# Stages of a fused graph-attention network: lags in slots in place of period boundaries, one shared PSUM bank, four row buffers

## The chip, the cores and the metric

The kernel runs on one core of one Trainium2 chip. Its five engines are TensorE (PE; its weight loads are shown as PEld), VectorE (DVE), ScalarE (ACT), GpSimd (POOL) and SyncE (SP), each with an instruction queue of its own, and they meet only at semaphores. The metric is the device time of one execution in microseconds, as a median over runs.

## The reference, cut to what matters

The input is `x` (16 batches, 512 tokens, 128 channels) and a 0/1 matrix `adj` (16, 512, 512). Four residual layers follow each other; nothing couples one batch with another.

```python
x = x + graph_attention_0(layernorm(x), adj)   # 8 heads of 16, masked where adj is 0
x = x + product_key_attention(layernorm(x))    # 8 heads of 128, below
x = x + graph_attention_1(layernorm(x), adj)   # 8 heads of 16, scores + adj * w_edge[head]
x = x + feed_forward(layernorm(x))             # 30 steps in a row, below
```

The second layer finds its keys and values for each token and head:

```python
sim = einsum(two query halves, two sets of 128 keys)        # 2 x 128 scores
scores, idx = top_k(sim, 16)                                # for each half
final, where = top_k(all sums of one score of each half, 16)
k = sum_j softmax(final)[j] * keys_table[row_j]             # 16 gathered rows of 128
v = sum_j softmax(final)[j] * values_table[row_j]
out = causal_softmax(q k^T) v, over the tokens;  out @ Wo
```

The fourth is a scan that can't be cut: `h += 0.01*tanh(h)`, `h *= sigmoid(h)`, a layernorm with weights and a 128x128 product, 30 times, with all 512 tokens of a batch at once.

## The kernel before, in words

A batch is 4 tiles of 128 tokens (`TILES`), and the unit of work of the three attention layers is one tile and one head: 32 units (`SLOTS`) a batch. The program is a software pipeline. Its stages are A (first attention), T (top-k search and row numbers of the second layer), W (gathered rows, scaled and summed on TensorE), C (causal attention of the second layer), B (third layer) and F (one of the 30 steps of the scan). In a **period** of 32 **slots** each active stage works on a batch of its own: A on batch p-1, T on p-2, C on p-3, B on p-4, F on p-5 (`LAG`). There are 20 periods: in the first only A runs, in the last only F. W runs two slots behind T (`sums`, lines L471 and L473, wait for rows that were searched two slots earlier).

Within a slot the order of the work on each engine is written out by hand in `slot` of that engine. TensorE: scores of A and B (L448, L449), query of C (L489), search product of T (L491), scores of C (L498), half of the sums of W, transposes of the probabilities (L379), products with the values (L458), C's product (L525), the other half of the sums, output product (L542). ScalarE: masked queries (L620), `wqs` (L641), the first tanh of F (L645), the copies of the last slot's sums to `KT` and `VV` (L569, L570), eight of the sixteen diagonal matrices `dg` (L633), then the exponentials (L625), copies of transposes (L629) and the rest. VectorE: F's first update (L841), the row maxima (L837), B's edge term (L848), the search (from L854 on), the grid of candidates, F's normalisation, the row numbers (L970) and the weights (L972) at the end. Each waits for the others by semaphores that count slots. So a slot is a chain over three engines, and a slot of one engine starts when its slot before is through.

The rows come by GpSimd: `gather` waits until the row numbers are ready and until TensorE has used the buffer (two buffers `G`, `row`, `wt`), then issues 16 indirect DMAs of 128 rows (L351). Gathers of unit m run beside the slots that search m+1 and sum m-1.

Between two periods stands a **boundary**. Each engine ends its period with a drain (L550, L697, L985) and waits for the other two. Then the work that belongs to a whole batch is done: output projections and residual sums of A and B, three layernorms, the transposes and the query, key and value products of the next stages, and the final sum of F. GpSimd has no boundary of its own, but no row numbers are made until the first slot after one is through.

Of the kernel before, what the change touches and what calls it, by code (L numbers as in the profile page):

```python
# [5 lines left out]
P = 128  # L21
NB, S, D = 16, 512, 128
TILES = S // P
H, HD = 8, 16
# [12 lines left out]
NCONST = 9 + H + NC  # L37


def active(stage, period):  # L40
    return 0 <= period - 1 - LAG[stage] < NB


def build(nc, a, out):
# [4 lines left out]
    LAST = NB + 4  # L49

    ctx = ExitStack()
    with ctx:
# [8 lines left out]
        def sem(name):  # L61
            return ctx.enter_context(nc.semaphore(name))

        starts = []

        def slot_sem(name, stage):

            s = sem(name)
            starts.append((s, SLOTS * (1 + LAG[stage])))
            return s  # L70

        def period_sem(name, first):

            s = sem(name)
            if first > 1:
                starts.append((s, first - 1))
            return s

# [5 lines left out]
        hoff = sb("hoff", [P, H])  # L84
# [12 lines left out]

        xin, x0, xa = sb("xin", [P, TILES, D]), sb("x0", [P, TILES, D]), sb("xa", [P, TILES, D])
        xg, xf = sb("xg", [P, TILES, D]), sb("xf", [P, TILES, D])
        xc = sb("xc", [P, TILES, D])  # L100
# [4 lines left out]
        adjt = [[sb(f"adj{g}{i}", [P, S]) for i in range(2)] for g in range(2)]  # L105
# [8 lines left out]

        xtT, xcT = sb("xtT", [P, S]), sb("xcT", [P, S])
# [10 lines left out]
        row = [sb(f"row{i}", [P, TOPK], u32) for i in range(2)]  # L126
        wt = [sb(f"wt{i}", [P, TOPK]) for i in range(2)]
# [6 lines left out]
        wqs, qs, ocT = sb("wqs", [P, P]), sb("qs", [P, P]), sb("ocT", [P, P])  # L134
        oc = qs

# [7 lines left out]
        tokens = lambda t: t[:].rearrange("p (t c) -> p t c", t=TILES)  # L144
        xnC, xnI, xnA = pr
        oTB, oTA, xTC = prT
        xTI = hT
# [8 lines left out]
        psO = [bank[7][:, 0:HD], bank[7][:, HD:2 * HD]]  # L156
        psH = psY = bank[5]
        psw = bank[5][:, 0:128]


        GS = ("A", "B")
        ld_w = sem("weights_loaded")
# [857 lines left out]
```

## Time and profile before

| | us |
|---|---|
| median of 3 runs | 12236.22 |
| lowest and highest | 12227.87, 12240.71 |
| profiled execution (its span, from the first instruction to the last) | 12252.2 |
| busy: PE | 9747.5 (80%) |
| busy: DVE | 8438.7 (69%) |
| busy: POOL | 8049.0 (66%) |
| busy: ACT | 6157.3 (50%) |
| issues of line L351 | 8192 |

No time is given for the profiled execution apart from its span. In a row of a timeline the columns are start, duration, engine, line, operation, output and inputs, and in brackets how long the engine had been idle before and what ended that. Register, branch and issuing instructions do not count as busy, so an engine's busy share isn't the share of time in which it can take no more work.

### The profile page before, as it was taken

The numbers are of one execution on the slowest core, as the hardware profiler recorded it, in microseconds if no ns is written. First come the engines' busy times: TensorE is split into PE (matmuls) and PEld (weight loads), VectorE is DVE, ScalarE is ACT, GpSimd is POOL, SyncE is SP. The second block draws the span as 40 slices with busy tenths as digits, with TensorE's granted clock in tenths as the row PEclk, the third lists the DMA queues.
The fourth block names the chain that finished last, engine by engine and source line by source line (L and its number), as shares of the span: only waits on it lengthen the run. The fifth ranks groups of instructions, "written<-read, shape, count | busy, mean of one in ns | idle before, by whom it ended". The sixth has DMA issues, their size and how long they took to land.

```text
span 12252.2 us, 213747 instructions
## 1 busy us (share of the span) xinstructions
PE 9747.5 (80%) x63293; PEld 8338.6 (68%) x63844; DVE 8438.7 (69%) x40077; ACT 6157.3 (50%) x19541; POOL 8049.0 (66%) x8267
## 2 busy tenths in 40 slices
PE   6567778888888888888888888888888888777764
PEld 3556667777777777777777777777777777666543
DVE  1444455677777777777777777777777777776666
ACT  1333445555555555555555555555555555544432
POOL 0777777777777777777777777777777777775000
PEclk5888888899999999999999999999999989898865
DMA  0333333333333333333333333333333333332000
GB/s 17 98 102 102 104 100 106 98 106 100 106 102 100 105 100 105 99 106 99 106 103 100 105 101 105 97 106 100 106 105 98 105 101 104 100 101 81 3 4 2
DMA packets 433196, 1129.49 MB, mean 92 GB/s; under 512 B 134608, under 2 KB 153552, under 8 KB 432208
## 3 DMA queue, kind: packets, MB, share of 16 engines
q0 software_dynamic: 393216, 1074.27, 30.9%
q1 hardware_dynamic: 39120, 44.84, 1.2%
q8 instruction: 407, 6.67, 0.2%
q14 instruction: 453, 3.71, 0.1%
HBM read 1114.38 MB, written 4.19 MB: 91 GB/s over the span
## 4 chain that ended last, share of the span: by engine, by line
PE 45%; ACT 24%; issue 9%; POOL 8%; DMA 7%; DVE 6%; another core or an unknown queue 0%; PEld 0%; ACTq 0%; SPq 0%; DVEq 0%; PEldq 0%; POOLq 0%
PE bank L471 17%; PE bank L473 15%; ACT dg L633 12%; POOL G L351 8%; DMA G<-in_table,row 7%; ACT prT L629 5%; PE bank L525 4%; PE bank L379 3%; ACT pr L625 3%; ACT hT L671 2%; PE bank L498 1%; PE bank L448 1%; PE bank L458 1%; PE bank L520 1%; ACT sg L645 1%
## 5 line engine op out<-in xcount | busy, mean ns | idle before, releaser
L351 POOL DMA_INDIRECT G<-in_table,row x8192 | 8040.7, 982 | 3209.0 <-issue 2598.0
L471 PE MATMUL bank<-dg,G 128*128 128x128 f32 x16384 | 3646.1, 309 | 1083.0 <-DMA G<-in_table,row 724.9
L471 PEld LDWEIGHTS bank<-dg,G 128*128 128x128 f32 x16384 | 2908.0, 222 | 1263.3 <-DMA G<-in_table,row 693.3
L473 PE MATMUL bank<-G,dg 128*128 128x128 f32 x16384 | 3558.8, 303 | 0.0
L473 PEld LDWEIGHTS bank<-G,dg 128*128 128x128 f32 x16384 | 2887.0, 220 | 0.0
L633 ACT ACTIVATE dg<-ident,wt 128x128 f32<-128x128 f32 x8192 | 2497.9, 399 | 0.0
L629 ACT ACTIVATE prT<-bank 128x512 f32<-128x512 f32 (+3 forms) x1536 | 785.9, 540 | 3107.7 <-PE bank L379 3107.7
L448 PE MATMUL bank<-kT,qz 128*128 128x512 f32 x2048 | 1145.5, 643 | 67.3 <-ACT qz L620 31.1
L837 DVE TENSOR_REDUCE nm<-bank 128x1 f32<-128x512 f32 (+3 forms) x1024 | 597.2, 583 | 817.3 <-remote 754.6
L458 PEld LDWEIGHTS bank<-vv,prT 128*128 128x128 f32 x8192 | 1024.3, 202 | 184.6 <-ACT prT L629 83.8
L458 PE MATMUL bank<-vv,prT 128*128 128x16 f32 (+1 forms) x8192 | 1068.9, 271 | 98.8 <-ACT prT L629 98.8
L379 PE MATMUL bank<-ident,pr 128*128 128x128 f32 x5568 | 859.0, 286 | 240.5 <-ACT pr L625 174.6
L841 DVE SCALAR_TENSOR_TENSOR h<-sg,hh 128x512 f32<-128x512 f32 x480 | 332.6, 693 | 1005.4 <-ACT sg L645 1004.6
L379 PEld LDWEIGHTS bank<-ident,pr 128*128 128x128 f32 x5568 | 690.4, 154 | 330.5 <-ACT pr L625 259.0
L525 PE MATMUL bank<-VV,prT 128*128 (+1 forms) x2560 | 470.4, 321 | 524.7 <-ACT prT L629 524.7
L525 PEld LDWEIGHTS bank<-VV,prT 128*128 128x128 f32 x2560 | 371.1, 214 | 612.3 <-issue 337.6
L687 ACT ACTIVATE ocT<-bank 128x128 f32<-128x128 f32 x512 | 142.2, 278 | 1155.2 <-PE bank L379 1155.2
L933 DVE RECIPROCAL rr<-rs 128x1 f32<-128x1 f32 x1536 | 179.9, 152 | 787.4 <-ACT pr L625 787.1
L625 ACT ACTIVATE pr<-bank,nm 128x512 f32<-128x512 f32 (+3 forms) x1024 | 618.4, 604 | 160.4 <-DVE nm L837 160.4
L520 PE MATMUL bank<-wf,hT 128*128 128x128 f32 x3840 | 581.1, 300 | 20.6 <-ACT hT L671 20.6
L848 DVE SCALAR_TENSOR_TENSOR pr<-adj,we,bank 128x512 f32<-128x512 f32 x512 | 382.5, 747 | 268.0 <-PE bank L449 214.6
L957 DVE SCALAR_TENSOR_TENSOR hh<-bank,ya,bf 128x128 f32<-128x128 f32 x1920 | 538.1, 343 | 29.5 <-PE bank L520 29.4
(153 smaller groups left out, 15439.5 us busy)
## 6 DMA issues: line engine op xcount, KB each, us to landing
G<-in_table,row POOLq DMA_INDIRECT x8192, 2.8
adj<-in_adj SPq DMA_DIRECT2D x128, 256.0 KB, 3.2
xin<-in_x SPq DMA_DIRECT2D x16, 256.0 KB, 4.1
out_y<-xf SPq DMA_DIRECT2D x16, 256.0 KB
wcq<-in_wcq SPq DMA_DIRECT2D x1, 512.0 KB, 4.3
wco<-in_wco SPq DMA_DIRECT2D x1, 512.0 KB, 4.7
G<-in_pkq SPq DMA_DIRECT2D x1, 512.0 KB, 8.2
G<-in_pkk SPq DMA_DIRECT2D x1, 512.0 KB, 10.3
```

The lines of the kernel that those rows point to most:

```text
L351: gp.indirect_dma_start(out=G[s][:, j, :], out_offset=None, in_=a["table"][:, :], in_offset=bass.IndirectOffsetOnAxis(ap=row[s][:, j:j + 1 ...
L379: last = pe.transpose(dst[:, t * P:(t + 1) * P], src[:, t * P:(t + 1) * P], ident[:])
L448: pe.matmul(SC[g][:], qz[g][:], kT[g][:], start=True, stop=False)
L458: last = pe.matmul(psO[g], prT[g][:, kt * P:(kt + 1) * P], vv[g][:, kt, bass.ds(h * HD, HD)], start=kt == 0, stop=kt == TILES - 1)
L471: pe.matmul(psK[s], G[s][:, j, 0:D], dg[s][:, j, :], start=j == 0, stop=j == TOPK - 1, skip_group_check=True)
L473: last = pe.matmul(psV[s], dg[s][:, j, :], G[s][:, j, D:2 * D], start=False, stop=j == TOPK - 1, skip_group_check=True)
L520: last = pe.matmul(psY[:, t * P:(t + 1) * P], hT[:, t * P:(t + 1) * P], wf[:], start=True, stop=True)
L525: last = pe.matmul(psC, prT[2][:, kt * P:(kt + 1) * P], VV[:, bass.ds((cbase + kt * H + h) * P, P)], start=kt == 0, stop=kt == tile)
L625: act.activation(pr[g][:, 0:cols], src, ACT.Exp, bias=nm[g][:], accum_out=rs[g][:]).then_inc(pr_ready[g], 1)
L629: act.activation(prT[g][:, 0:cols], SC[g][:, 0:cols], ACT.Copy).then_inc(ptsb_ready[g], 1)
L633: last = act.activation(dg[s][:, j, :], ident[:], ACT.Copy, scale=wt[s][:, j:j + 1])
L837: dve.tensor_reduce(nm[g][:], src, AX, ALU.max, negate=True).then_inc(nm_ready[g], 1)
```

## The change: what it does

There are no boundaries and no drains. All stages count slots from the start of the program, and each starts a fixed number of slots after A: T 10, W 13, C 14, B 48, F 83 (`LA` to `LF`). The program has 594 slots (`END`). In every slot each engine's `slot` asks for every stage whether a unit falls there.

The work of a batch is cut into pieces of a tile and put inside slots: in each group of eight slots, a tile's output of A is transposed in one (`P_TURN`), projected, added, normalised and transposed back in the next (`P_PROJ`, `P_NORM`); likewise for the inputs of B (`Q_NORM`, `Q_TURN`) and for its output (`R_TURN`, `R_PROJ`). Once a batch, the input is normalised (`I_NORM`), and the query, key and value products for A and for B stand in the first slot of that stage's batch. All of these pass through one PSUM bank (`turn`, bank 6), in an order written down in `turns()`; a producer on TensorE waits until the use before is read out. On VectorE these pieces stand at the head of the slot, ahead of F's first update and of the row maxima.

There are four buffers of rows, row numbers and weights (`GBUF`) in place of two; one set of diagonal matrices and one bank for the sums in place of two; `KT` and `VV` hold one batch in place of two. ScalarE copies the last slot's sums ahead of F's first tanh, and the copy `wqs` is gone. Loops on the engines run over whole periods of 32 slots that are written out.

```diff
-LAG = {"A": 0, "T": 1, "C": 2, "B": 3, "F": 4}
...
+LA, LT, LW, LC, LB, LF = 0, 10, 13, 14, 48, 83
+GBUF = 4
+I_NORM, I_TURN, I_QKV = -5, -4, 0
+P_TURN, P_PROJ, P_NORM = LA + 8, LA + 9, LA + 9
+Q_NORM, Q_TURN, X_KEEP, B_QKV = LC + 9, LC + 9, LC + 16, LB
+R_TURN, R_PROJ = LB + 9, LB + 10
+F_END = LF + ITERS
+END = SLOTS * (NB - 1) + F_END + 1
+FIRST, LAST = 3, NB - 1
+TAIL = (END + SLOTS - 1) // SLOTS
...
+def tiled(n, lag):
+    m = n - lag
+    return (m // SLOTS, m % SLOTS // H) if m % H == 0 and 0 <= m < NB * SLOTS else None
...
+    for n in range(I_TURN, END):
+        use("I_turn", once(n, I_TURN))
+        use("I_k", once(n, I_QKV))
+        use("P_proj", tiled(n, P_PROJ))
+        use("R_proj", tiled(n, R_PROJ))
+        use("B_k", once(n, B_QKV))
+        use("I_v", once(n, I_QKV))
+        use("B_v", once(n, B_QKV))
+        use("R_turn", tiled(n, R_TURN))
+        use("P_turn", tiled(n, P_TURN))
+        use("P_back", tiled(n, P_NORM))
+        use("Q_turn", tiled(n, Q_TURN))
+    return count
+TURNS = turns()
+TURNS_A_BATCH = 1 + 2 + 2 + 6 * TILES
...
-        G = [sb(f"G{i}", [P, TOPK, 2 * D]) for i in range(2)]
-        dg = [sb(f"dg{i}", [P, TOPK, P]) for i in range(2)]
-        KT = sb("KT", [P, 2 * SLOTS * P])
-        VV = sb("VV", [P, 2 * SLOTS * P])
...
+        G = [sb(f"G{i}", [P, TOPK, 2 * D]) for i in range(GBUF)]
+        dg = sb("dg", [P, TOPK, P])
+        KT = sb("KT", [P, SLOTS * P])
+        VV = sb("VV", [P, SLOTS * P])
...
-        psK = [b[:, 0:128] for b in (bank[3], bank[6])]
-        psV = [b[:, 128:256] for b in (bank[3], bank[6])]
...
+        psK, psV = bank[3][:, 0:128], bank[3][:, 128:256]
...
+        turn = bank[6]
...
+        def periods(eng, slot):
+            for p in range(min(FIRST, TAIL)):
+                for o in range(SLOTS):
+                    slot(p, p, o)
+            with eng.Fori(FIRST, LAST) as p:
+                for o in range(SLOTS):
+                    slot(p, FIRST, o)
+            for p in range(LAST, TAIL):
+                for o in range(SLOTS):
+                    if SLOTS * p + o < END:
+                        slot(p, p, o)
...
+            with gp.Fori(0, NB * SLOTS, GBUF) as m:
+                for i in range(GBUF):
+                    gp.wait_ge(row_ready, gp.snap(m + (i + 1)))
+                    gp.wait_ge(sum_ready, gp.snap(m + (i - GBUF + LW + 2)))
+                    gp.sem_inc(fetch_begun, 1)
+                    for j in range(TOPK):
+                        gp.indirect_dma_start(out=G[i][:, j, :], out_offset=None, in_=a["table"][:, :],
+                                              in_offset=bass.IndirectOffsetOnAxis(ap=row[i][:, j:j + 1], axis=0)
...
+            def keys_queries(p, like, b, g, name, wq, wk, src):
+                free_turn(p, like, name, b)
+                pe.matmul(SC[g][:], wq[:], src[:], start=True, stop=True).then_inc(qproj_ready[g], 1)
+                pe.matmul(turn[:], wk[:], src[:], start=True, stop=True).then_inc(turn_ready, 1)
...
+                if (b := once(n, I_TURN)) is not None:
+                    turn_input(p, like, b)
+                if (b := once(n, I_QKV)) is not None:
+                    keys_queries(p, like, b, 0, "I_k", w0q, w0k, xTI)
+                if (u := tiled(n, P_PROJ)) is not None:
+                    project(p, like, u, "P_proj", 0, w0o)
+                if (u := tiled(n, R_PROJ)) is not None:
+                    project(p, like, u, "R_proj", 1, w1o)
+                if (b := once(n, B_QKV)) is not None:
+                    keys_queries(p, like, b, 1, "B_k", w1q, w1k, xTC)
...
+                if (b := once(n, I_QKV)) is not None:
+                    values(p, like, b, "I_v", w0v, xTI)
+                if (b := once(n, B_QKV)) is not None:
+                    values(p, like, b, "B_v", w1v, xTC)
+                if (u := tiled(n, R_TURN)) is not None:
+                    turn_heads(p, like, u, "R_turn", 1)
...
+                if (u := tiled(n, P_TURN)) is not None:
+                    turn_heads(p, like, u, "P_turn", 0)
+                if (u := tiled(n, P_NORM)) is not None:
+                    turn_norm(p, like, u, "P_back", nP_ready, xnA)
+                if (u := tiled(n, Q_TURN)) is not None:
+                    turn_norm(p, like, u, "Q_turn", nQ_ready, xnC)
...
+                    act.wait_ge(qproj_ready[0], batches(act, p, like, b, 1, 1))
+                    act.activation(qT[0][:], SC[0][:], ACT.Identity, bias=b0q[:])
+                    count = turn_count(act, p, like, "I_k", b)
+                    act.wait_ge(turn_ready, count)
+                    act.activation(kT[0][:], turn[:], ACT.Identity, bias=b0k[:]).then_inc(turn_used, 1)
+                    act.wait_ge(turn_used, count)
...
+                if (w := at(n - 1, LW)) is not None:
+                    _, tile, h = w
+                    act.wait_ge(sum_ready, v)
+                    act.activation(KT[:, part(h * TILES + tile)], psK, ACT.Copy)
+                    act.activation(VV[:, part(h * TILES + tile)], psV, ACT.Copy).then_inc(sumsb_ready, 1)
+                if F is not None:
+                    act.wait_ge(f_ready, inputs(act, p, like, F))
+                    act.activation(sg[:], (hh if F[1] else hn)[:], ACT.Tanh).then_inc(th_ready, 1)
+                if W is not None:
...
+                if (b := once(n, F_END)) is not None:
+                    dve.wait_ge(f_ready, batches(dve, p, like, b, ITERS + 1, ITERS + 1))
+                    dve.wait_ge(xf_ready, batches(dve, p, like, b, 1, 1))
+                    if b:
+                        dve.wait_ge(stored, batches(dve, p, like, b, 16, 0))
+                    dve.tensor_tensor(xo[:], xf[:], hh[:], ALU.add).then_inc(o_ready, 1)
+                if (b := once(n, SLOTS + I_NORM)) is not None and b + 1 < NB:
+                    norm_input(p, like, b + 1)
+                if (u := tiled(n, P_PROJ)) is not None:
+                    b, t = u
+                    dve.wait_ge(ld_x0, batches(dve, p, like, b, 16, 16))
+                    c = put(dve.tensor_tensor(x0[:, t, :], x0[:, t, :], b0o[:], ALU.add))
+                    dve.wait_ge(turn_ready, turn_count(dve, p, like, "P_proj", u))
+                    need(c)
+                    c = put(dve.tensor_tensor(xa[:, t, :], turn[:, 0:P], x0[:, t, :], ALU.add))
+                    need(c)
+                    dve.sem_inc(turn_used, 1)
+                    if t == TILES - 1:
+                        dve.sem_inc(x0_used, 1)
+                    layernorm([(xnA[:], xa[:, t, :])], nP_ready)
+                if (u := tiled(n, R_PROJ)) is not None:
+                    b, t = u
+                    dve.wait_ge(turn_ready, turn_count(dve, p, like, "R_proj", u))
+                    c = put(dve.tensor_tensor(xr[:, t, :], turn[:, 0:P], xg[:, t, :], ALU.add))
+                    need(c)
+                    dve.sem_inc(turn_used, 1)
+                    layernorm([(hn[:, t, :], xr[:, t, :])], f_ready if t == TILES - 1 else None)
+                if (u := tiled(n, Q_NORM)) is not None:
+                    layernorm([(xnC[:], xa[:, u[1], :])], nQ_ready)
+                if (u := tiled(n, X_KEEP)) is not None:
+                    put(dve.tensor_copy(xg[:, u[1], :], xa[:, u[1], :]))
...
+                    if n - LT >= GBUF:
+                        dve.wait_ge(gathered[i], lin(dve, p, 16 * TOPK * SLOTS // GBUF, 16 * TOPK * ((o - LT) // GBUF)))
...
-            def boundary(p, like):
+            def norm_input(p, like, b):
+                dve.wait_ge(ld_x, batches(dve, p, like, b, 16, 16))
+                layernorm([(xnI[:, t, :], xin[:, t, :]) for t in range(TILES)], nI_ready)
+                dve.wait_ge(nI_ready, batches(dve, p, like, b, 1, 1))
```

## Rows read from the trace of the kernel before

**Rows 1.** The page: engine busy times, and TensorE's granted clock in 40 slices.
```profile
PE 9747.5 (80%) x63293; PEld 8338.6 (68%) x63844; DVE 8438.7 (69%) x40077; ACT 6157.3 (50%) x19541; POOL 8049.0 (66%) x8267
...
PEclk5888888899999999999999999999999989898865
```
**Rows 2.** All waits: who waited for whom, us in total, times, longest.
```profile
POOL G L351 <- issue: 2598.0, 8020, 3.7
...
POOL G L351 <- DVE row L970: 449.5, 149, 307.2
...
POOL G L351 <- PE bank L473: 161.6, 23, 20.2
```
**Rows 3.** Line L351, the gathers: ns least/median/most, first and last start.
```profile
L351 POOL DMA_INDIRECT G<-in_table,row x8192: 942/949/1842, 320.5 to 11262.0; - x200
```
**Rows 4.** Window of the gathers: us; busy (x) PE, PEld, DVE, ACT, POOL; clock; DMA.
```profile
320.00:11263.00 10943.00, 8923.32 (x60095) 7751.33 (x60605) 7714.85 (x37098) 5753.95 (x18620) 8040.70 (x8192) 0.91 0.36 102
```
**Rows 5.** Timeline of POOL: start, us, idle before; a boundary, another one's copies.
```profile
5104.91 1.02 POOL L351 DMA_INDIRECT G<-in_table,row  x1 [18.52 <-PE bank L473]
...
3011.36 1.02 POOL L351 DMA_INDIRECT G<-in_table,row  x1 [0.30 <-issue]
```
**Rows 6.** Timeline of DVE through a boundary and into the slot after it.
```profile
2999.09 0.23 DVE L972 TENSOR_SCALAR wt<-ew,trec 128x16 f32<-128x16 f32 x1
...
3008.54 0.17 DVE L724 TENSOR_SCALAR va<-mv 128x8 f32<-128x8 f32 x1
...
3010.96 1.12 DVE L745 TENSOR_SCALAR pr<-xc,mv,ya 128x128 f32<-128x128 f32 x4
...
3026.60 0.69 DVE L841 SCALAR_TENSOR_TENSOR h<-sg,hh 128x512 f32<-128x512 f32 x1 [1.86 <-ACT sg L645]
```
**Rows 7.** Timeline of PE: two whole slots of tile 0.
```profile
3125.20 2.10 PE L448 MATMUL bank<-kT,qz 128*128 128x512 f32 x4
...
3132.58 0.80 PE L471 MATMUL bank<-dg,G 128*128 128x128 f32 x2 [3.63 <-DMA G<-in_table,row]
3133.17 0.63 PE L473 MATMUL bank<-G,dg 128*128 128x128 f32 x2
...
3135.68 0.39 PE L473 MATMUL bank<-G,dg 128*128 128x128 f32 x2
...
3148.49 2.10 PE L448 MATMUL bank<-kT,qz 128*128 128x512 f32 x4
...
3165.79 0.59 PE L448 MATMUL bank<-kT,qz 128*128 128x512 f32 x1
```
**Rows 8.** Timeline of DVE in the second of these slots, and after it.
```profile
3148.73 0.70 DVE L841 SCALAR_TENSOR_TENSOR h<-sg,hh 128x512 f32<-128x512 f32 x1 [3.57 <-ACT sg L645]
...
3166.04 0.69 DVE L841 SCALAR_TENSOR_TENSOR h<-sg,hh 128x512 f32<-128x512 f32 x1 [0.54 <-ACT sg L645]
```
**Rows 9.** Timeline of DVE: A's first and eleventh slot, and the first with T.
```profile
49.58 0.69 DVE L837 TENSOR_REDUCE nm<-bank 128x1 f32<-128x512 f32 x1 [2.17 <-remote]
...
126.84 0.69 DVE L837 TENSOR_REDUCE nm<-bank 128x1 f32<-128x512 f32 x1 [2.08 <-remote]
...
310.31 0.69 DVE L837 TENSOR_REDUCE nm<-bank 128x1 f32<-128x512 f32 x1 [2.51 <-remote]
```
**Rows 10.** Timeline of ACT: F's first tanh, with B active, then alone.
```profile
11685.25 0.63 ACT L645 ACTIVATE sg<-hh 128x512 f32<-128x512 f32 x1 [3.69 <-DVE hh L957]
...
11976.51 0.63 ACT L645 ACTIVATE sg<-hh 128x512 f32<-128x512 f32 x1 [3.69 <-DVE hh L957]
...
12020.57 0.63 ACT L645 ACTIVATE sg<-hh 128x512 f32<-128x512 f32 x1 [3.32 <-DVE hh L957]
...
12240.83 0.63 ACT L645 ACTIVATE sg<-hh 128x512 f32<-128x512 f32 x1 [3.32 <-DVE hh L957]
```
**Rows 11.** Timeline of DVE: two slots with B alone.
```profile
11988.09 0.75 DVE L848 SCALAR_TENSOR_TENSOR pr<-adj,we,bank 128x512 f32<-128x512 f32 x1 [1.01 <-remote]
...
11996.50 0.75 DVE L848 SCALAR_TENSOR_TENSOR pr<-adj,we,bank 128x512 f32<-128x512 f32 x1 [2.08 <-PE bank L449]
```

More of the change, by code:

```diff
@@ L308, in _ @@
+            periods(sp, slot)
             sp.wait_ge(stored, 16 * NB)
@@ new lines, in slot @@
+                if (b := once(n, B_QKV)) is not None:
+                    keys_queries(p, like, b, 1, "B_k", w1q, w1k, xTC)
+                for g in range(2):
+                    if stage[g] is not None:
+                        b, tile, h = stage[g]
+                        if h == 0:
+                            pe.wait_ge(mask_ready[g], batches(pe, p, like, b, TILES, tile + 1))
+                        scores(g, tile)
+                if C is not None:
+                    pe.matmul(psq, wcq[:, part(C[2])], xtT[:, part(C[1])], start=True, stop=True).then_inc(q_ready, 1)
@@ new lines, in slot @@
+                if (b := once(n, B_QKV)) is not None:
+                    act.wait_ge(qproj_ready[1], batches(act, p, like, b, 1, 1))
+                    act.activation(qT[1][:], SC[1][:], ACT.Copy)
+                    count = turn_count(act, p, like, "B_k", b)
+                    act.wait_ge(turn_ready, count)
+                    act.activation(kT[1][:], turn[:], ACT.Copy).then_inc(turn_used, 1)
+                    act.wait_ge(turn_used, count)
+                for g in range(2):
+                    if stage[g] is not None:
+                        head_q(g, *stage[g][1:])
@@ new lines, in slot @@
+                if (u := tiled(n, R_TURN)) is not None:
+                    take(p, like, "R_turn", u, oT[1][:], turn[:, 0:P])
+                for g in range(2):
+                    if stage[g] is not None:
+                        probs(g, S)
+                if F is not None:
+                    act.wait_ge(h1_ready, steps(act, p, like, F))
+                    act.activation(sg[:], h1[:], ACT.Tanh, scale=0.5).then_inc(sg_ready, 1)
+                if (u := tiled(n, P_TURN)) is not None:
+                    take(p, like, "P_turn", u, oT[0][:], turn[:, 0:P])
@@ new lines, in slot @@
+                if (u := tiled(n, P_NORM)) is not None:
+                    take(p, like, "P_back", u, xtT[:, part(u[1])], turn[:, 0:P])
+                if (u := tiled(n, Q_TURN)) is not None:
+                    take(p, like, "Q_turn", u, xTC[:, part(u[1])], turn[:, 0:P])
+                for g in range(2):
+                    if stage[g] is not None:
+                        copy_T(g, S)
+                if C is not None:
+                    probs(2, (C[1] + 1) * P)
+                if F is not None:
+                    act.wait_ge(h2t_ready, steps(act, p, like, F))
@@ L698, in _ @@
-            periods(act, one)
+            periods(act, slot)
         @block.vector
@@ L872, in slot @@
+                if T is not None:
                     need(a1)
```

847 lines of the change are left out of this document (321 added, 526 removed).

## The prediction

> **What bounds the kernel now.** I first read the busy times [rows 1]. They name TensorE (80%), and that misleads here: no engine is full, and an issuing instruction doesn't count as busy. So the second view is who waited for whom, for GpSimd alone [rows 2]. It had 8020 idle times that nothing ended ("issue"), 2598.0 us together, 0.32 us each: the pause between one indirect DMA and the next. Line L351 takes 949 ns at the median [rows 3], and with the pause that is a gather each 1.25 us. Over the whole stream [rows 4] 8192 gathers were busy for 8040.7 us; with the 2598.0 us that is 10,639 of 10,943 us. GpSimd, shown as 66% busy, takes no more work from the first gather to the last: one unit of 16 gathers costs 20.8 us.
>
> It waits for others in two ways only [rows 2]: for row numbers (449.5 us, of which 307.2 us is the start) and for a free buffer (161.6 us). 449.5 + 161.6 - 307.2 = 303.9 us in 171 waits; every wait has the ordinary 0.3 us pause in it, so what is lost is 303.9 - 171 x 0.305 = 252 us. The third view shows where: GpSimd's timeline at a boundary has an idle time of 18.52 us [rows 5]. There are 15 boundaries inside the stream, and 252 / 15 = 17 us. On VectorE a boundary lasts from the last weights of one period (2999.09) to F's first update of the next (3026.60), 27.5 us [rows 6]; GpSimd works through 10 us of it with the rows it has.
>
> The fourth view is a slot on TensorE [rows 7], since GpSimd bounds only as long as the other chain is shorter. From the scores of one slot to those of the next it took 23.3 us (3125.20 to 3148.49) with 3.63 us of waiting for a gather, and 17.3 us (3148.49 to 3165.79) where the gather was there. VectorE in this second slot [rows 8] idles 0.54 us before its next one: it needs 16.8 of the 17.3 us. So a slot of tile 0 needs 17.3 us when nothing is missing; in the later tiles the causal stage has up to three more blocks of transposes, products and maxima. No row prices these alone. They cost between nothing and 3.5 us (17.3 + 3.5 is the 20.8 us of the gathers, and inside a period GpSimd never waited); I take 0.7 us in the mean over four tiles, nearer the low end, as each block is a few instructions of 0.2 to 0.6 us [rows 7]. Mean slot 18 us, against 20.8 us of gathers.
>
> **The sum, on the profiled execution (12,252.2 us).** It has three parts: until the first gather, 320.5 us [rows 3]; the stream, 11,263 - 320.5 = 10,942.5 us; after it, 12,252.2 - 11,263 = 989 us.
>
> *Start.* The old kernel runs 32 slots of A, and T starts behind the first boundary; the new one starts T in slot 10. Ten slots of A take 126.84 - 49.58 = 77.3 us [rows 9]. One of them (`P_PROJ`) now has two additions and a layernorm of one tile ahead of its maxima. A layernorm's twelve small dependent steps took 10.96 - 8.54 = 2.42 us for eight tiles at once [rows 6], and they are as long for one; statistics, aggregation and scaling of one tile are 0.9 us (the scaling 1.12 / 4 = 0.28 us), the two additions 0.6 us: 3.9 us, with the transposes around them 4.4 us. From the maximum of the first slot with T to the first gather it was 320.5 - 310.31 = 10.2 us [rows 3, 9]. So 49.6 + 77.3 + 4.4 + 10.2 = 141.5 us: 179 us less.
>
> *Stream.* Row numbers of a unit are made three slots ahead of its sums, with four buffers. When TensorE waits for the gather of unit m, the numbers of m+1 and m+2 are there and those of m+3 are made in this slot: GpSimd has some 40 us in hand. No slot lasts 40 us any more, so all 252 us of stalls go: 10,942.5 - 252 = 10,690.5 us.
> That costs nothing as long as the other engines stay under 32 x 20.8 = 666 us a batch. Their slots were 32 x 18 = 576 us. What goes into them: four times 3.9 us (`P_PROJ`), four times 3.6 us (`R_PROJ`) and four times 3.3 us (`Q_NORM`) = 43 us on VectorE; the input's layernorm 5 us, F's result and the values' addition 1.4 us; the query and key products of A and B, before which no score of that slot can start, 4.5 us each = 9 us (estimate: four 128x512 matmuls of 2.1 us per two [rows 7], less what overlaps, and two ScalarE copies). ScalarE's copies of the sums move ahead of F's tanh, 0.5 us on the chain of each slot = 16 us, against 5 us for `wqs` that goes. 576 + 43 + 5 + 1.4 + 9 + 11 = 645 us, 20.2 us a slot. The cover is 21 us a batch, thin, but most of these terms are upper bounds: the maxima wait for TensorE's scores anyway. Below it the extra work is worth nothing; where it is wrong by more, the whole excess is paid 15 times.
> The instructions on queues: SyncE has one more load a batch (`x0`) and loads A's matrix one tile ahead into one buffer, seven slots before use; TensorE's and ScalarE's transposes and copies (16 a batch of 0.3 us) lie beside VectorE's pieces. GpSimd's queue loses nothing and gains nothing but a loop of four.
> The pace of a gather while VectorE does what used to stand in boundaries: in a boundary, beside the scaling of a layernorm [rows 6], a gather took 1.02 us against 0.949 [rows 5, 3]. With 16 such scalings a batch that is at most 16 x 0.07 = 1 us, 17 us in all; I take nothing, and keep it for the range.
> The Trainium skill ("SBUF — State Buffer", "SBUF: two separate sides") says that VectorE in a two-port mode, or GpSimd, takes the shared port pair for a whole instruction and the other is blocked. By that rule each scaling or copy would hold up a gather for its whole 0.3 us, some 6 us a batch and 100 us in all. The gather of 1.02 us agrees with a short touch and not with a full block.
>
> *Tail.* The last unit's gather is followed by these slots. 524, the last with sums: the landing and wake-up 2.8 us, then from the first sums to the next slot's scores 15.9 us (3132.58 to 3148.49) [rows 7], a little less with A and T gone: 18 us. 525 with C, B and F: 11 us, as the next kind and a little. Slots with B and F last (11,976.51 - 11,685.25) / 27 = 10.8 us [rows 10]: 526 to 528, 32.4 us, plus a `Q_NORM` and B's products, 7.8 us; 531 to 559, 29 x 10.8 = 313 us, plus three `R_PROJ`, 10.8 us. Slots 529 and 530 have B alone, 8.4 us each [rows 11], and one `R_PROJ`: 20.4 us. 560 to 562: 14 us. Then 30 steps of F alone, (12,240.83 - 12,020.57) / 28 = 7.87 us each [rows 10]: 236 us. The end 3.5 us. Sum: 18 + 11 + 40.2 + 20.4 + 323.8 + 14 + 236 + 3.5 = 667 us: 322 us less than 989, as a whole period of C, B and F and three boundaries go.
>
> 141.5 + 10,690.5 + 667 = 11,499 us, 753 us (6.1%) less. The median of the runs stands 16 us below the profiled span (0.13%), so the forecast is 11,485 us.
>
> **Rivals.**
> *1. The other chain is the bound, a little.* If a full slot's mean is 21.4 instead of 20.2 us, the some 440 slots from the start of F (83) to the last gather (522) cost 0.6 us more each: +260 us, 11,745 us. For it: a cover of only 21 us, the pieces stand at VectorE's head, and VectorE needs 16.8 of 17.3 us. Against: my terms are mostly upper bounds, and 40 us are in hand across tiles.
> *2. GpSimd slows down beside VectorE's new work,* fully blocked by each scaling: 11,585 us. Against: the row of 1.02 us.
> *3. Slower than before.* TensorE idles at VectorE's head pieces and falls to the lower of its two clock levels (1.2 in place of 2.4 GHz). Behind 3.63 us of idling a pair of matmuls took 0.63 us instead of 0.39 [rows 7], so a slot whose 32 pairs of sums all run low is 7.7 us longer. It ends above the old time from the point where the mean full slot passes 20.8 + 753 / 440 = 22.5 us, that is where 2.3 of the 7.7 us fall on the mean slot, three sums in ten. With half of them low a slot is 20.2 + 3.9 = 24.1 us, and the time 11,499 + 440 x 3.3 = 12,950 us. Against: the granted clock is in the ninths of the page where all stages run [rows 1], with idle times of that size already in every other slot.
> *4. The stalls stay,* because rows are waited for in another way (buffers freed late): +252 us, 11,735 us. Against: three slots of lead.
>
> **How the numbers follow.** Forecast 76%, own range 11,430 to 11,560 (tail and start by 30 us each, 17 us of contention, 40 us of fetches in written-out loops); rival 1 or 4 13%, rival 2 7%, rival 3 3%, the rest 1%. The range of 8 in 10 goes from 11,410 to 11,700: it takes in rival 2 and the lower half of rival 1. A change under 0.2% (24 us) could not be told from none. Faster 0.96, same 0.01, slower 0.03.
>
> **What would show it.** GpSimd's waits for row numbers and for buffers fall from 611 us to some 200, nearly all at the start, the first gather starts near 141 us and the last ends near 10,832. TensorE still waits for a gather in most slots. If instead GpSimd shows many waits of 1 to 5 us on row numbers, the other chain bounds, and the slots with `P_PROJ` and `R_PROJ` would be the long ones. If gathers get longer than 0.98 us in the mean, rival 2 holds. The forecast is wrong if slots after 83 last over 21 us in the mean.

## The result, and the profile after

The changed kernel takes 11,312.99 us (median of four runs, 11,301.49 to 11,323.21), against 12,238.47 us for the kernel before in the same session: a ratio of 0.9249 with a 95% interval of 0.9236 to 0.9262. Its profiled execution has a span of 11,316.5 us. It is faster by 925 us where the prediction had 753, and lies 97 us below the lower end of the predicted range.

The page of the changed kernel: engine busy times, then its 40 slices, and the chain that ended last.

```profile
PE 9366.4 (83%) x63844; PEld 8031.6 (71%) x63844; DVE 8665.1 (77%) x42277; ACT 6116.9 (54%) x19221; POOL 8041.4 (71%) x8259
...
POOL 4777777777777777777777777777777777777500
PEclk7888999999999999999999999999999999999865
...
POOL 63%; issue 21%; PE 8%; ACT 5%; DVE 3%; POOLq 0%; DMA 0%; SPq 0%; DVEq 0%; ACTq 0%
```

GpSimd works from the first slice on. A slice of 283 us is too long to show a boundary of 27.5 us, so the boundaries have to be read from the waits below. TensorE's granted clock stands at nine tenths from the fifth slice to the fourth last, where before it stood at eight in seven of the early slices and again in some of the last [rows 1]. The kernel is still bound by the gathers: 63% of the chain is GpSimd, and 21% is "issue", which is mostly the pause behind each gather.

All waits of the changed kernel (who waited for whom: us in total, times, longest), and then the line of the gathers in it (ns least/median/most, first and last start, and what GpSimd waited for before them):

```profile
POOL G L371 <- issue: 2614.4, 8188, 119.8
```

```profile
L371 POOL DMA_INDIRECT G<-in_table,row x8192: 942/947/1841, 131.8 to 10660.6; - x200
its engine sat idle before it (us, times) until:
  issue: 2614.4, 8188
  PE bank L463: 0.6, 2
  DVE row L932: 0.6, 2
```

Before, the 8192 gathers had 8020 idle times without a releaser and 172 with one (the start and 171 more), these 611 us together [rows 2]. Now four have one, and their 0.3 us each is the ordinary pause. The 119.8 us is the idle time ahead of the first gather. So from 131.8 us to the last gather GpSimd never stood longer than the ordinary pause. The prediction expected some 200 us of such waits at the start; the first gather's wait is 120 us and is booked under "issue".

The changed kernel cut at the first and at the end of the last gather (us; busy time and instructions of PE, PEld, DVE, ACT and POOL; granted clock; DMA share; GB/s):

```profile
131.80:10661.80 10530.00, 8914.28 (x62169) 7705.03 (x62169) 8181.35 (x40210) 5903.97 (x18795) 8033.87 (x8192) 0.94 0.37 107
0.00:131.80 131.80, 75.06 (x228) 45.77 (x228) 30.73 (x126) 25.01 (x58) 7.53 (x67) 0.70 0.14 34
10661.80:11316.50 654.70, 377.10 (x1447) 280.78 (x1447) 453.03 (x1942) 187.97 (x371) 0.00 (x0) 0.59 0.01 3
```

These three lengths answer to the three terms of the prediction:

| | before [rows 3, 4] | predicted | measured after | miss |
|---|---|---|---|---|
| until the first gather | 320.5 | 141.5 | 131.8 | -9.7 |
| the stream of gathers | 10,942.5 | 10,690.5 | 10,529.6 | -160.9 |
| behind the last gather | 989 | 667 | 655.0 | -12 |

The stream holds nearly the whole miss. The gathers' own busy time did not move: 8033.87 us against 8040.70 [rows 4]. What shrank is idle time, and by more than the 252 us of stalls. That is the question for the experiments. The rows of before that hold the answer had been in the trace all the time. Here is GpSimd's timeline in the kernel before (start, us, what, and in brackets the idle time ahead of it), at two places in the middle of a period:

```profile
465.31 1.39 POOL L351 DMA_INDIRECT G<-in_table,row  x1 [0.30 <-issue]
467.01 0.95 POOL L351 DMA_INDIRECT G<-in_table,row  x1 [0.30 <-issue]
470.40 0.96 POOL L351 DMA_INDIRECT G<-in_table,row  x1 [2.44 <-issue]
471.66 0.95 POOL L351 DMA_INDIRECT G<-in_table,row  x1 [0.30 <-issue]
...
3440.46 0.95 POOL L351 DMA_INDIRECT G<-in_table,row  x1 [0.30 <-issue]
3443.78 0.95 POOL L351 DMA_INDIRECT G<-in_table,row  x1 [2.37 <-issue]
```

The gather at 467.01 is number 112 (counted from 0), that at 470.40 is number 113; 3440.46 and 3443.78 are numbers 2352 and 2353, and 2353 is 21 x 112 + 1. Over the whole trace there are 72 such pauses, one behind each 112 gathers, always between the first and the second gather of a unit, 153.1 us beyond the ordinary 0.305 us. There is a 73rd such place, before gather 8177, and it has no pause: it lies in the last unit, and the last two units signal two semaphores of their own (`gathered_last`). The view of waits hid the 72 pauses: no semaphore wait of GpSimd's own ends them, so they are booked as "issue" and spread over 8020 idle times. The longest one, "3.7", stands in the row [rows 2] behind the total. After the change there is no pause between two gathers longer than 0.32 us. Gathers 112 to 114 of the changed kernel:

```profile
276.45 0.95 POOL L371 DMA_INDIRECT G<-in_table,row  x1 [0.30 <-issue]
277.70 0.96 POOL L371 DMA_INDIRECT G<-in_table,row  x1 [0.30 <-issue]
278.96 0.95 POOL L371 DMA_INDIRECT G<-in_table,row  x1 [0.30 <-issue]
```

251.7 us of stalls + 153.1 us of pauses + 6.8 us of gather time = 411.6 of the 412.9 us by which the stream is shorter.

### The profile page after: what moved, and what is told of

Its sections match the earlier page's. It is cut to its first block, busy times and chain, and to the rows that moved or that the text cites. A ratio compares the mean times of both kernels' runs of the same rounds, so it can differ in the third digit from the quotient of the medians.

```text
span 11316.5 us, 209784 instructions
## 1 busy us (share of the span) xinstructions
PE 9366.4 (83%) x63844; PEld 8031.6 (71%) x63844; DVE 8665.1 (77%) x42277; ACT 6116.9 (54%) x19221; POOL 8041.4 (71%) x8259
## 4 chain that ended last, share of the span: by engine, by line
POOL 63%; issue 21%; PE 8%; ACT 5%; DVE 3%; POOLq 0%; DMA 0%; SPq 0%; DVEq 0%; ACTq 0%
POOL G L371 63%; PE bank L461 2%; ACT dg L601 2%; PE bank L463 2%; PE bank L537 1%; PE bank L391 1%; ACT prT L596 1%; PE bank L450 1%; ACT pr L592 1%; DVE hh L918 1%; ACT sg L631 1%; PE bank L543 0%; DVE h L842 0%; DVE h L799 0%; ACT hT L662 0%
## 5 line engine op out<-in xcount | busy, mean ns | idle before, releaser
L371 POOL DMA_INDIRECT G<-in_table,row x8192 | 8033.9, 981 | 2615.6 <-issue 2614.4
L461 PE MATMUL bank<-dg,G 128*128 128x128 f32 x16384 | 3498.4, 298 | 677.6 <-issue 541.9
L463 PE MATMUL bank<-G,dg 128*128 128x128 f32 x16384 | 3434.9, 294 | 0.0
L461 PEld LDWEIGHTS bank<-dg,G 128*128 128x128 f32 x16384 | 2778.7, 213 | 823.2 <-issue 665.4
L463 PEld LDWEIGHTS bank<-G,dg 128*128 128x128 f32 x16384 | 2763.0, 212 | 0.0
L440 PE MATMUL bank<-kT,qz 128*128 128x512 f32 x2048 | 1098.0, 619 | 48.0 <-ACT qz L587 42.7
L450 PE MATMUL bank<-vv,prT 128*128 128x16 f32 x8192 | 1034.9, 267 | 52.9 <-ACT prT L596 52.9
L799 DVE SCALAR_TENSOR_TENSOR h<-sg,hh 128x512 f32<-128x512 f32 x464 | 321.8, 693 | 902.4 <-ACT sg L631 898.9
L391 PE MATMUL bank<-ident,pr 128*128 128x128 f32 x5376 | 803.1, 281 | 121.5 <-ACT pr L592 121.5
L543 PE MATMUL bank<-VV,prT 128*128 128x128 f32 x2560 | 476.7, 323 | 502.6 <-ACT prT L596 502.6
L497 PE MATMUL bank<-KT,qs 128*128 128x512 f32 (+3 forms) x1024 | 412.8, 485 | 250.3 <-ACT qs L638 250.2
L537 PEld LDWEIGHTS bank<-wf,hT 128*128 128x128 f32 x3840 | 537.1, 216 | 33.7 <-ACT hT L662 33.7
```

Of the source, the lines that this page charges most:

```text
L371: gp.indirect_dma_start(out=G[i][:, j, :], out_offset=None, in_=a["table"][:, :], in_offset=bass.IndirectOffsetOnAxis(ap=row[i][:, j:j + 1 ...
L391: last = pe.transpose(dst[:, part(t)], src[:, part(t)], ident[:])
L440: pe.matmul(SC[g][:], qz[g][:], kT[g][:], start=True, stop=False)
L450: last = pe.matmul(psO[g], prT[g][:, part(kt)], vv[g][:, kt, h * HD:(h + 1) * HD], start=kt == 0, stop=kt == TILES - 1)
L461: pe.matmul(psK, G[i][:, j, 0:D], dg[:, j, :], start=j == 0, stop=j == TOPK - 1, skip_group_check=True)
L463: last = pe.matmul(psV, dg[:, j, :], G[i][:, j, D:2 * D], start=False, stop=j == TOPK - 1, skip_group_check=True)
```

## The experiments

The theories after this reading. The change did three things to GpSimd's stream at once: its loop has four units for two, there are four row buffers for two, and four landing semaphores for two. Theory L: the pauses hang on the loop's length. Theory R: on the row buffers. Theory S: on the landing semaphores. The second question is what the prediction called its thin cover, 21 us a batch, and what in the new kernel the stalls' disappearance rests on. Start, stream and tail below are cut as in the table.

**b_loop4: the loop alone, in the kernel before.**

```diff
-            with gp.Fori(0, NB * SLOTS - 2, 2) as m:
-                for s in range(2):
-                    gather(m + s, s, gathered[s])
+            with gp.Fori(0, NB * SLOTS - 4, 4) as m:
+                for k in range(4):
+                    gather(m + k, k % 2, gathered[k % 2])
+            for s in range(2):
+                gather(NB * SLOTS - 4 + s, s, gathered[s])
```

> The kernel before, with one edit: GpSimd's loop writes out four units of gathers a turn in place of two; still two row buffers and two landing semaphores. The trace of before has 72 pauses of 2.4 us between gathers, one after each 112 gathers, 153 us beyond the usual 0.3 us; the trace of after has none. Theory S (semaphores): GpSimd's descriptor ring comes round each 112 gathers, and it then waits for the newest gather that uses the landing semaphore of the entries it reuses; with two semaphores in turn that is the one just issued. S expects the 72 pauses to stay, 12,238 us. Theory L (loop): the pauses come from a loop of two units. L expects them gone, 12,085 us. Theory R (row buffers): they come from having two row buffers; R expects them to stay.

Measured: 12,233.78 us, ratio 1.0002 (0.9991 to 1.0012). All 72 pauses stay, 153.7 us, and so do the 15 stalls. Theory L falls.

**b_sem4: four landing semaphores with the old two row buffers.** The loop is that of b_loop4, since four semaphores need it.

```diff
-        gathered = [sem(f"gathered{i}") for i in range(2)]
+        gathered = [sem(f"gathered{i}") for i in range(4)]
...
+                    gather(m + k, k % 2, gathered[k])
...
-                        pe.wait_ge(gathered[s], (n - s) * P - (2 * SLOTS + 2) * P + 256)
+                        k = (h - 2) % 4
+                        pe.wait_ge(gathered[k], snap(pe, (n - 2 - k) * 64 - 2 * SLOTS * 64 + 256))
```

> The kernel before with its two row buffers, but four landing semaphores, one for each unit modulo four (so GpSimd's loop has four units, and the slots of the other engines are written out in pairs). S expects no pause over 1 us inside a period, 153 us less: 12,085 us, with the 15 stalls at boundaries (252 us) as before. R expects 72 pauses and 12,238 us. L expects what S expects here; the kernel with the loop alone tells them apart.

Measured: 12,058.11 us, ratio 0.9857 (0.9841 to 0.9874). The stream is 10,761.6 us for 10,942.5, start and tail within 14 us of before. The same place of its timeline, gathers 111 to 114:

```profile
462.24 0.97 POOL L349 DMA_INDIRECT G<-in_table,row  x1 [0.30 <-issue]
463.51 0.95 POOL L349 DMA_INDIRECT G<-in_table,row  x1 [0.30 <-issue]
464.76 1.39 POOL L349 DMA_INDIRECT G<-in_table,row  x1 [0.30 <-issue]
466.46 0.95 POOL L349 DMA_INDIRECT G<-in_table,row  x1 [0.30 <-issue]
```

No pause of the old kind is left behind any 112 gathers; four idle times of 1.1 to 1.5 us, 4.4 us beyond the ordinary pause, and a few of 0.6 us or less stand inside units at other places. The waits of GpSimd in it:

```profile
POOL G L349 <- issue: 2434.8, 7970, 1.5
POOL G L349 <- DVE row L972: 577.8, 198, 305.6
POOL G L349 <- PE bank L474: 75.5, 24, 23.3
```

"issue" fell by 163 us from the 2598.0 of [rows 2], of which 148 are the pauses; the rest goes with 50 fewer idle times (15 us). The two other rows are the boundaries, which stay. Theory S holds and R falls: the semaphores take the pauses away in a kernel whose buffers, boundaries and order are the old ones. (The slots of the other engines are written out in pairs for it; b_split does without that.)

**b_split: four semaphores, another turn.** Each unit's first eight gathers signal one of its buffer's two semaphores, its last eight the other.

```diff
+        late = [sem(f"gathered_late{i}") for i in range(2)]
...
-                                          ).then_inc(signal, 16)
+                                          ).then_inc(signal if j < 8 else second, 16)
...
-                        pe.wait_ge(gathered[s], (n - s) * P - (2 * SLOTS + 2) * P + 256)
+                        for q in (gathered[s], late[s]):
+                            pe.wait_ge(q, (n - s) * 64 - (2 * SLOTS + 2) * 64 + 128)
```

> The kernel before with its two row buffers; each unit's first eight gathers report to one of a pair of semaphores (the pair of its buffer) and its last eight to the other of the pair, so four landing semaphores are in turn as in b_sem4, but the turn comes round every second unit and not every fourth. Theory 'turn': the pause of about 2.4 us after every 112 gathers (seven units) is a wait tied to how soon the same landing semaphore comes back to the same place of the queue; with a turn of two units it stays: about 72 pauses, 153 us, a time within 0.2% of before (12,238). Theory 'number': what counts is how many signals each semaphore collects, or how many semaphores share them (each takes 128 a unit here and 256 before); four semaphores of any turn take the pauses away as in b_sem4: none after gathers 112, 224 and so on, stream about 10,760 us, time about 12,060 (ratio 0.985). If the pauses stay but come at another spacing, both are too simple.

Measured: 12,067.48 us, ratio 0.9864 (0.9836 to 0.9893), stream 10,761.7 us: the same as b_sem4. One of the 73 places where the old pause would stand has one of 1.8 us, and five of 1.0 to 1.7 us stand elsewhere. So how soon a semaphore comes round again is not what counts; that there are four is, or that each collects fewer signals. It also needed no loop of four, so b_sem4's gain was not the loop with the semaphores.

**a_two: the changed kernel with two row buffers and two landing semaphores.** The sums then come one slot sooner behind the row numbers.

```diff
-LA, LT, LW, LC, LB, LF = 0, 10, 13, 14, 48, 83
-GBUF = 4
+LA, LT, LW, LC, LB, LF = 0, 10, 12, 13, 48, 83
+GBUF = 2
...
+        gathered_last = [sem(f"gathered_last{i}") for i in range(GBUF)]
```

> The kernel after with two row buffers and two landing semaphores, W 12 and C 13 slots behind A in place of 13 and 14, and GpSimd's loop of two units; slots without boundaries as in after. Theory 1: the lead of the rows isn't needed once no boundary stands in the way, as TensorE is at most some 7 us late (in the first slot of a batch), under the 20 us that two buffers give. Then no stall over 5 us comes back, the 72 pauses do (S, R and L alike), and the time is 11,313 + 153 = 11,466 us. Theory 2: four buffers are what carries the gain at the first slot of a batch; then there are 15 more stalls of up to 7 us, 11,570 us.

Measured: 11,516.14 us, ratio 0.9418 (0.9402 to 0.9434), 203 us above the changed kernel. Start 132.5, stream 10,713.0, tail 666.2. The 72 pauses are back at the same places, 153.0 us:

```profile
276.34 0.95 POOL L372 DMA_INDIRECT G<-in_table,row  x1 [0.30 <-issue]
279.62 0.95 POOL L372 DMA_INDIRECT G<-in_table,row  x1 [2.33 <-issue]
```

A further 36.6 us are eleven short stalls, one in most batches, all in the batch's first slot, where the new masks and the query, key and value products of A stand. They are gone with the two further buffers and the slot more of lead, which carry GpSimd over a first slot of some 27 us (mean in the changed kernel, against 20.4 for the others). The time lies between the two that were expected: the pauses came back as all theories had it, and the stalls are fewer and shorter than the second theory had them. **a_two4**, the same with GpSimd's loop written for four units, was to see whether the loop matters there:

> The last one with GpSimd's loop of four units, still two row buffers and two landing semaphores. S and R expect the 72 pauses as there, 11,466 us; L expects none, 11,313 us.

Measured: 11,519.13 us, ratio 0.9418 (0.9399 to 0.9437), 72 pauses. It doesn't.

**b_half and a_half: how long the other chain is.** Each unit fetches 8 of its 16 rows in both kernels; the other eight row buffers' places hold a constant, and all later work is done on them.

```diff
-                for j in range(TOPK):
+                for j in range(8):
```

> The kernel before with 8 of the 16 gathers of each unit (the other eight rows hold a constant; all products and sums stay), so that GpSimd needs some 10.3 us a slot and can't be the bound. It shows the pace of the other engines' chain with its boundaries. Theory of the prediction: a full slot takes 18 us (17.3 in tile 0) and a boundary 27.5 us, a batch 32 x 18 + 27.5 = 603 us against 686: 15 such periods give about 11,000 us. If a slot needed 19.5 us, a batch would take 651 us and the time would be 11,700 us.

> The kernel after with 8 of the 16 gathers of each unit (the other eight rows hold a constant). It shows the pace of the chain with the pieces of a batch inside the slots. The prediction put it at 645 us a batch, 20.2 us a slot: then 12 batches at full load take 0.4 us a slot less than the gathers (20.57 us), and the time is some 11,150 us. Rival: most of VectorE's pieces are hidden by its waits at the head of a slot (TensorE, at most 8.7 us late at the first slot of a batch, is back in five slots, 1.3 us each): then a slot is 19.3 us at most and the time is 10,750 us or less.

Measured: b_half 10,731.64 us, ratio 0.8768 (0.8751 to 0.8786); a_half 10,408.39 us, ratio 0.8504 (0.8487 to 0.8521). GpSimd's waits, b_half first, then a_half:

```profile
POOL G L353 <- PE bank L475: 3703.4, 441, 31.4
POOL G L353 <- issue: 1160.7, 3585, 2.3
```

```profile
POOL G L373 <- DVE row L934: 3545.0, 413, 13.7
POOL G L373 <- issue: 1271.2, 3588, 112.5
POOL G L373 <- PE bank L465: 876.1, 95, 16.1
```

Both are faster than by the prediction's slots (11,000 and 11,150 us); for a_half it is the rival's side, 10,750 us or less. In both the gathers now wait for the other engines nearly every unit, so the batch shows what those engines need: from one batch's sums to the next 593.6 us before (first slot 41.3, the others 16.6 to 20.0, 17.8 in the mean) and some 604 us after (first slot some 24). With the full gathers the changed kernel's batch is 658.9 us. So the cover is some 55 us a batch, not the predicted 21. And the reverse side: where gathers don't bound, the lagged slots are 10 us a batch *slower* than the periods with boundaries. The stream of a_half is 9,576.3 us against 9,399.8, and all of its advantage is the start (187 us) and the tail (315 us).

**a_pad2: does the cover exist, slot by slot?** Two dependent maxima over 1024 columns stand at the head of every slot of VectorE.

```diff
+                for _ in range(PAD):
+                    need(put(dve.tensor_reduce(spare[:], wco[:].rearrange("p h c -> p (h c)"), AX, ALU.max)))
```

> The kernel after with two more maxima over 1024 columns (some 1.1 us each, one after the other) at the head of each slot on VectorE, 2.3 us a slot; nothing reads their result. It measures the cover that GpSimd's pace gives. If the chain needs 20.2 us a slot, only 0.4 us of it is hidden: 11,313 + 440 x 1.9 = 12,150 us. If it needs 19.3 us or less, at least 1.3 us is hidden: 11,313 + 440 x 1.0 = 11,750 us or less. If GpSimd covered more than 2.3 us, nothing would change.

Measured: 11,460.98 us, ratio 0.9364 (0.9345 to 0.9383). The longest wait of GpSimd for rows or a buffer behind its first gather is the ordinary pause:

```profile
POOL G L373 <- issue: 2617.4, 8170, 129.0
POOL G L373 <- DVE row L936: 4.6, 15, 0.3
POOL G L373 <- PE bank L465: 2.1, 7, 0.3
```

That is under both times that were expected, 12,150 and 11,750 us. The batch stays at 659.4 us and the stream at 10,536.7 (+7): some 2.3 us in each slot, 74 us a batch, cost nothing where the gathers bound. 74 is more than the 55 us of cover, so part of the maxima must have run in VectorE's own idle times. The span's 140 us more are 9 us of start and 124 us of tail, where no gather covers them, and those 7.

**a_drain: is it the drained meeting itself?** The changed kernel with all three engines emptied and met at each batch's first slot.

```diff
+        def meet(eng, me, p, o):
+            if o == 0 and not (isinstance(p, int) and p == 0):
+                eng.drain().then_inc(met[me], 1)
+                for k in range(3):
+                    if k != me:
+                        eng.wait_ge(met[k], p)
```

> The kernel after with a meeting of TensorE, ScalarE and VectorE at the start of each batch's first slot: each drains its queue and waits for the other two; no work is moved. It puts the drained boundary back alone. Theory of the prediction: GpSimd has some 40 us in hand by the four row buffers, and what the meeting costs (about 3 us in the trace of before, from the end of one slot to the first work of the boundary) is inside it: no change, 11,313 us. Rival: the first slot of a batch is where TensorE is already 8.7 us late, the meeting adds to it, and GpSimd stalls: 5 us a batch, 11,390 us.

Measured: 11,315.95 us, ratio 0.9253 (0.9236 to 0.9269): the changed kernel's time. Stream 10,526.2 us, no stall. A meeting costs nothing where four buffers cover it. In the old kernel with its two buffers it was not tried alone; there the likely cost of a boundary is the length of the work that stood in it while only two units of rows were ready, 27.5 us on VectorE [rows 6], of which GpSimd lost 17.

## Why the prediction missed, step by step

*What bounds the kernel: right, with one flaw that made the miss.* GpSimd took no more work, and that held before and after. But the prediction wrote "one unit of 16 gathers costs 20.8 us" from (8040.7 + 2598.0) / 512, and took the whole of "issue" as the pause between two gathers. It was two things: 0.305 us ahead of nearly every gather, and 153.1 us in 72 long pauses. The undisturbed unit is (8033.9 + 8191 x 0.305) / 512 = 20.57 us. Its mean was 2598.0 / 8020 = 0.324 us, beside a timeline row with 0.30 [rows 5]; the difference to 0.305, 0.019 x 8020, is the 152 us. The failed step is this one, in the stream's term: "10,942.5 - 252 = 10,690.5 us", which carried the pauses over unchanged. b_sem4 priced them on their own: its stream is 180.9 us shorter than before, 148 of it the pauses, 62 the gathers' busy time (7,979.0 us against 8040.7), less 29 us by which its boundary stalls are longer (280.4 against 251.7).

*All 252 us of stalls go: right.* Not one is left. The reason given, three slots of lead, is only a small part of it: in a_two, with two buffers and a slot less of lead, 36.6 us of stalls are left, so some 215 us go because no boundary stands in the way any more.

*The cover: right that it holds, its size was wrong.* The sum of 645 us a batch was to be an upper bound and was one, by some 41 us (a_half: 604). The slot of 18 us was right (b_half: 17.8). What was too large is what the pieces add: 69 us in the sum, and 604 - 32 x 17.8, some 34 us, by the two half runs. Which pieces, the runs don't tell; that VectorE can do added work in its waits is what a_pad2 points to.

*Start: 9.7 us too long.* Two terms. A's first maximum comes at 44.30 us for 49.58 [rows 9], 5.3 us sooner, which the prediction took as unchanged. VectorE's timeline of the changed kernel, the first, ninth, tenth and eleventh of A's maxima:

```profile
44.30 0.69 DVE L795 TENSOR_REDUCE nm<-bank 128x1 f32<-128x512 f32 x1 [7.67 <-PE bank L441]
...
104.69 0.69 DVE L795 TENSOR_REDUCE nm<-bank 128x1 f32<-128x512 f32 x1 [2.59 <-PE bank L441]
114.14 0.69 DVE L795 TENSOR_REDUCE nm<-bank 128x1 f32<-128x512 f32 x1
121.29 0.69 DVE L795 TENSOR_REDUCE nm<-bank 128x1 f32<-128x512 f32 x1 [2.09 <-PE bank L441]
```

Ten slots take 77.0 us with `P_PROJ` in them. The prediction had 77.3 + 4.4. The slot from 104.69 to 114.14 is 9.4 us long for the usual 7.6, and its successor with 7.15 us gives back 0.5: `P_PROJ` costs some 1.4 us, as the engine would have waited 2.1 us for the scores anyway. This was the prediction's own caution ("the maxima wait for TensorE's scores anyway"), applied to the cover and not to this term. 5.3 + (81.7 - 77.0) = 10.0 us; the last piece, from the eleventh maximum to the first gather, is 10.5 us for 10.2.

*Tail: 12 us too long.* From the last gather to F's first tanh behind the two slots without F, 79.8 us (10,661.5 to 10,741.30) where 18 + 11 + 40.2 + 20.4 = 89.6 stood: that is 9.8 of the 12, in the slots right behind the last gather, each priced as a full one. The rest fits: 335.8 us for 337.8 up to the first step of F alone, and 239.4 for 239.5 from there to the end. ScalarE's timeline of the changed kernel, the tanh of F where B joins in, and the first and the last where F is alone:

```profile
10741.30 0.62 ACT L631 ACTIVATE sg<-hn 128x512 f32<-128x512 f32 x1
...
11077.07 0.63 ACT L631 ACTIVATE sg<-hn 128x512 f32<-128x512 f32 x1 [4.95 <-DVE hn L723]
...
11305.21 0.63 ACT L631 ACTIVATE sg<-hh 128x512 f32<-128x512 f32 x1 [3.32 <-DVE hh L918]
```

*Rival 1 (the other chain bounds) falls:* b_half and a_half put that chain 55 us under the gathers. *Rival 2 (GpSimd slowed by the scaling of the moved layernorms) falls:* a gather takes 981 ns in the mean, as before (981 and 982). Both kernels have 16 such scalings a batch; 204 gathers met one for 68 before, as the boundaries are gone. Of the 204 one lasted over 1.1 us, and it began beside L799, an operation of the kind told of in the last section. The Trainium skill's rule ("SBUF — State Buffer", "SBUF: two separate sides"), which would have cost some 100 us here, by the prediction's estimate, on the reading that each scaling blocks for its whole length, does not show at this place. *Rival 3 (TensorE at its low clock level) falls:* the stream's granted clock rose from 0.91 [rows 4] to 0.94. *Rival 4 (the stalls stay) falls* with the waits above.

The range was built from the costs that the prediction doubted, and all of them made the time longer. Nothing in it allowed for an idle time of GpSimd that was already in the trace and could also go.

*What stays open.* What GpSimd waits for in the 72 pauses. Shown are the place, the length, and that four landing semaphores in place of two take them away, by their number or by the fewer signals on each. In the pauses of the kernel before, the next gather begins some 0.9 us after the last packet of the gather just issued, so it may be a wait for that one to land; no run tested this. "Four semaphores take them away" is no general rule either: in a_half, with four semaphores and eight gathers a unit, 42 pauses of about 1.6 us beyond the ordinary one stand inside units, each 96 gathers behind the last. Not tried: three or eight semaphores, or the changed kernel with four row buffers and two semaphores.

## What to carry to other kernels

Don't divide an engine's total of idle time by its count and call the quotient its pace: take the median of single gaps from the timeline, multiply, and look for what is left over; here 0.305 us was right and 0.324 us was not, and the 0.019 us between them were 153 us of the end. Where a queue of software-issued gathers bounds, the number of semaphores on which they land is a thing to try by itself: it was worth 1.4% in the old kernel with its buffers and its order kept. And a cover is measured best by taking half of the bounding work away: it told in one pair of runs that the lagged slots are 10 us a batch slower. They still win, since GpSimd's gathers take longer than either.

## What the runs showed of the hardware beyond that

A run of indirect gathers on two landing semaphores pauses some 2.4 us behind every 112 gathers (72 times in 8192 in the kernel before, b_loop4, a_two and a_two4), and with units of 8 gathers as with 16: in b_half, which has 4096 gathers, all 36 such places show it.

The gathers are not all alike. Their median is 947 ns, their mean 981: 570 of the 8192 in the changed kernel last over 1.1 us and carry 263 of the 276 us above the median. They are those that begin while VectorE is at certain operations, or within 0.02 us of their start: 231 of them at L899, 192 at L842, 108 at L799, and 38 at three others (L758, L766, L912). 569 of the 570 end 0.81 to 0.87 us behind the end of that operation (the one left is the first gather of all), so the earlier in it a gather begins, the longer it takes, up to 1.84 us. A gather that begins in the first 0.7 us of L899 (864 columns, two inputs, 1.04 us long) is held in 223 of 225 cases, one in the first 0.4 us of L842 (512 columns, two inputs, 0.68 us) in 180 of 180. Beside the reduction of 864 columns (L924), which lasts as long as L899 and has one input, it is 0 of the 425 that begin in its first 0.5 us; beside the small layernorm steps (L703 to L709) no long gather lay. Of the 223 that begin up to 0.2 us before L899 none is lengthened. Two pairs from the changed kernel's two timelines, each GpSimd's gather and VectorE's operation that runs at its start:

```profile
3303.21 1.79 POOL L371 DMA_INDIRECT G<-in_table,row  x1 [0.30 <-issue]
5106.59 1.11 POOL L371 DMA_INDIRECT G<-in_table,row  x1 [0.30 <-issue]
```

```profile
3303.14 1.04 DVE L899 TENSOR_TENSOR hit<-pos,iota 128x864 f32<-128x864 uint32 x1
5106.16 0.68 DVE L842 SCALAR_TENSOR_TENSOR h<-sg,h 128x512 f32<-128x512 f32 x1
```

The first gather ends at 3305.00, 0.82 us behind the operation's end (3304.18), the second at 5107.70, 0.86 us behind (5106.84). Few gathers begin in the first 0.7 us of L912, the second operation of 864 columns and two inputs, as it follows closely on L899; in the kernel before, with the same operation on L951, 88 of 89 such gathers are long. Why these operations hold up a gather and the reduction doesn't was not tested by a run.

The kernel before shows the same extra (mean 982 ns), so the change neither cost nor gained here. The 263 us are more than the pauses were worth, and nothing here tried to take them away.
